# A key-difference product ahead of TensorE's stage step, and its rectifying between two exponentials

### What does this kernel compute?

```python
def bot_attention(x, qkv_w, rw, rh):            # per layer; 4 heads, HD = 16, hw = 1024
    qkv = conv2d(x, qkv_w, 0).reshape(b, 3, HEADS, HD, hw)
    q, k, v = (qkv[:, 0], qkv[:, 1], qkv[:, 2])
    r = (rw + rh).reshape(1, HEADS, HD, hw)
    logits = jnp.einsum('bhdi,bhdj->bhij', q, k + r) * HD ** (-0.5)
    a = jax.nn.softmax(logits, axis=-1)
    out = jnp.einsum('bhij,bhdj->bhdi', a, v)
...
x = x + _L0_conv_ref(_ln_c(x), ...)             # cv1, 2 x (3x3 conv, attention, 1x1 conv), cv2
t = _to_tokens(x)
t = t + _L0_ffn_ref(_ln_t(t), ...)              # top-16 of two key products, top-16 of their sums
```

### Which lines change?

TensorE's list for a tick took the third score product behind the stage step, the row steps and the third shifted product; it now takes it right behind the second score product, in front of the stage step. This holds for all ticks with score products, also for those of the first six attentions. ScalarE rectified that product behind the tick's fourth exponential; it now does so between the third exponential and its own part of the stage step, so ahead of the fourth exponential. The waits inside the functions are as they were.

```diff
@@ ScalarE, the loop over ticks
                 for d in attend_at(tick):
                     exponential(HEADS * d + 2)
+                for n in scores_at(tick)[2:3]:
+                    if rectified(n // 2):
+                        rectify(n // 2)
                 if tick in STAGE:
                     stage(tick, *STAGE[tick])
                 if tick in SPLIT_AT:
                     second_part(*SPLIT_AT[tick])
                 for d in attend_at(tick):
                     exponential(HEADS * d + 3)
-                for n in scores_at(tick)[2:3]:
-                    if rectified(n // 2):
-                        rectify(n // 2)
@@ TensorE, the loop over ticks
                 for n in tiles[1:2]:
                     scores(n)
+                for n in tiles[2:3]:
+                    scores(n)
                 if tick in STAGE:
                     stage(tick, *STAGE[tick])
...
                 for n in rest[2:3]:
                     shifted(n)
-                for n in tiles[2:3]:
-                    scores(n)
```

### What does the profiler show before the change?

The page is one execution under the profiler, slowest core; times in us unless marked ns, Lnnn a source line. Parts: engine busy times, 40 slices in busy tenths (PEclk is TensorE's granted clock), DMA queues, the critical chain, the costliest instruction groups (busy, mean ns, idle before and its releaser), DMA issues.

```text
span 2023.1 us, 30454 instructions
## 1 busy us (share of the span) xinstructions
PE 1576.9 (78%) x7623; PEld 572.9 (28%) x7746; DVE 1455.7 (72%) x8751; ACT 1029.4 (51%) x1935; POOL 600.4 (30%) x1047
## 2 busy tenths in 40 slices
PE   2768997899998888888988788878787867856332
PEld 1422232233333232322332233223232212222111
DVE  3124745566668786678777877887778968899996
ACT  0001662454655665657676757676766654632211
POOL 5010011110121433224342434243423432344443
PEclk9995997999999998899989998999899987976565
DMA  1020211212204030313031302222020020000000
GB/s 42 21 47 27 43 23 46 49 33 58 48 20 82 21 41 6 55 43 71 1 60 42 70 1 42 50 49 43 27 35 32 12 50 6 27 1 11 1 12 11
DMA packets 42729, 68.73 MB, mean 34 GB/s; under 512 B 11092, under 2 KB 17720, under 8 KB 42552
## 3 DMA queue, kind: packets, MB, share of 16 engines
q1 hardware_dynamic: 42552, 66.77, 15.8%
HBM read 43.28 MB, written 22.94 MB: 33 GB/s over the span
## 4 chain that ended last, share of the span: by engine, by line
PE 49%; DVE 30%; ACT 8%; issue 7%; DMA 3%; SPq 2%; another core or an unknown queue 1%; POOL 0%; ACTq 0%; POOLq 0%; DVEq 0%
PE PS L1191 8%; PE PS L1219 7%; PE PS L1209 7%; PE PS L1272 6%; DVE simr L964 4%; DVE srt L969 4%; DVE candr L984 3%; PE PS L1148 3%; ACT P L800 3%; DVE candr L996 3%; DVE srt L958 3%; DVE rel L1020 2%; DMA part_scratch<-parts 2%; DVE top L978 2%; DVE mx L1023 2%
## 5 line engine op out<-in xcount | busy, mean ns | idle before, releaser
L800 ACT ACTIVATE P<-PS 128x512 f32<-128x512 f32 x1024 | 566.7, 595 | 139.2 <-PE PS L1209 108.8
L1209 PE MATMUL PS<-Qs,Ks 128*128 128x512 bf16 x908 | 358.1, 398 | 89.1 <-ACT P L800 86.3
L1191 PE MATMUL PS<-Ks,Qs 128*128 128x512 bf16 x698 | 281.0, 406 | 84.5 <-DVE mx L1020 41.5
L1023 DVE TENSOR_REDUCE mx<-PS 128x1 f32<-128x512 f32 x384 | 247.0, 684 | 136.1 <-PE PS L1191 112.3
L782 ACT ACTIVATE rel<-PS 128x512 f32<-128x512 f32 x320 | 191.3, 598 | 257.3 <-PE PS L1191 253.1
L1020 DVE CUSTOM_DVE_ANT_0 rel<-rel,PS 128x512 f32<-128x512 f32 x320 | 217.2, 679 | 113.6 <-PE PS L1191 75.5
L1219 PE MATMUL PS<-P,vt 128*32 128x512 f32 x2048 | 285.4, 631 | 0.4
L1209 PEld LDWEIGHTS PS<-Qs,Ks 128*128 128x128 bf16 x1024 | 103.5, 102 | 542.5 <-ACT P L800 414.1
L1148 PE MATMUL PS<-sim_w,TC 128*128 128x512 f32 x256 | 168.9, 748 | 58.7 <-ACT sim L755 53.7
L964 DVE MATCH_REPLACE8 simr<-srt,sim 128x64 f32<-128x64 f32 x1024 | 200.2, 208 | 0.0
L1191 PE MATMUL PS<-Kd,Qs 128*128 128x512 bf16 x319 | 128.2, 402 | 39.3 <-ACT P L800 20.1
(11 more groups left out here) (168 smaller groups left out, 2141.7 us busy)
## 6 DMA issues: line engine op xcount, KB each, us to landing
part_scratch<-parts SPq DMA_DIRECT2D x48, 256.0 KB, 2.2
Qs<-part_scratch SPq DMA_DIRECT2D x96, 128.0 KB
Ks<-part_scratch SPq DMA_DIRECT2D x96, 128.0 KB
xc<-in_x SPq DMA_DIRECT2D x8, 512.0 KB, 4.6
t_scratch<-T SPq DMA_DIRECT2D x8, 512.0 KB, 3.0
T_res<-t_scratch SPq DMA_DIRECT2D x8, 512.0 KB, 5.1
X_res<-in_x SPq DMA_DIRECT2D x8, 512.0 KB, 5.8
out_dram<-late SPq DMA_DIRECT2D x16, 256.0 KB, 2.0
```

Source lines behind the costliest of these rows:

```text
L800: act.activation(P[:, d % 2, n % HEADS, :], PS[:, ST[n % 2], :], ACT.Exp, scale=float(HD) ** -0.5).then_inc(p_ready, 1)
L1023: dve.tensor_reduce(mx[:, q % 2, row, kh:kh + 1], PS[:, MX[kh], :], AX.X, ALU.max).then_inc(mx_done, 1)
L1191: pe.matmul(PS[:, MX[kh], :], Qs[o % 2][:, h, q0:q0 + 128], keys_of, start=True, stop=True).then_inc(mx_ready, 1)
L1209: pe.matmul(PS[:, ST[n % 2], :], Ks[s][:, h, 128 * c:128 * c + 128], half_of(Qs[s][:, h, :], half), start=True, stop=True).then_inc(st_rea ...
```

### How long did it take before?

| | |
|---|---|
| time, median of 3 (lowest to highest) | 2024.99 us (2021.5 to 2033.08) |
| the profiled execution: its time, its span | 2024.92 us, 2023.1 us |
| TensorE busy | 1576.9 us (78%) |
| VectorE busy | 1455.7 us (72%) |
| ScalarE busy | 1029.4 us (51%) |
| GpSimd busy | 600.4 us (30%) |
| chain that ended last | PE 49%, DVE 30%, ACT 8%, issue 7% |
| granted TensorE clock, mean | 0.895 of full speed |

### What was expected?

It took late ticks as bound by a TensorE-ScalarE loop through the fourth exponential, and early TensorE as nearly without idle time. Stage steps 64 us plus loop 18 less 27 regained gave 55 us more: 2080 us, range 2030 to 2125.

### Faster or slower?

Run time went up by 2.6%.

The kernel takes 2079.07 us (median of 3; 2076.26 to 2080.94) against 2024.99 us before: a ratio of 1.0255, 95% interval 1.0209 to 1.0301. The profiled execution took 2079.07 us, its span is 2077.3 us.

What follows compares the result with a forecast made beforehand.

Steps and rivals of the forecast that it cites:

- about 0.4 us for each of 160 stage steps: TensorE, ticks with score products: the moved product waits for its bank and delays the stage step, 64 us in all.
- The same step in the late ticks: TensorE, late ticks: the moved product waits for the first rectifying, so the stage step starts about 0.4 us later.
- the rectifying ahead of the fourth exponential lengthens a loop: ScalarE and TensorE, some 60 other late ticks: weighing starts later, about 0.3 us lost each, 18 us.
- 27 us taken back elsewhere: ScalarE: rectifying no longer precedes the next tick's first two exponentials, which helps where it runs late; a third regained.
- The counter-case: Late ticks: the 0.21 us wait ahead of the second rectifying vanishes in 160 ticks, about 1991 us; faster had chance 0.10.

### Why the total came out as forecast, and where its split was wrong

**Main cause.** Every engine walks through the same ticks, each with its own list of steps. The kernel lost 54 us because, in the ticks with the score products of the first six attentions (the early ticks), the third score product was put ahead of TensorE's stage step (a piece of another image's convolution, projections or norms), and there it waits for VectorE's first maximum to free the PSUM bank that both products use; the stage step, for whose inputs the trace shows no wait there, stands behind it in TensorE's list and waits too. With the move made in those early ticks alone the kernel took 2076.16 us, ratio 1.0228; with the product behind the stage step in the same ticks it took 2026.9 us, ratio 0.999. TensorE's waits for those maxima rose from 12.4 to 46.3 us in the traces. In a traced tick the stage step started 1.05 us behind the second score product instead of 0.31, and over all 60 early stage steps this gap grew by 45.9 us, most of the 55.7 us by which the early ticks grew. Another 8.2 us arose in 12 early ticks that have no stage step but row steps or projections behind the moved product.

The Trainium skill, "PSUM — Partial Sum Buffer", section "Engine vs sequencer instructions", says that matmuls start and complete in program order. The trace agrees: the stage step started 0.32 us behind the moved product, at 408.07 after 407.75, and not before it.

**Total: forecast 2080 us, measured 2079.07 us.** That the total came so close is luck: the forecast put about 24 us on the early ticks, which lost about 46 when changed alone, and about 30 on the late ones, those of the last ten attentions (39 and 18 lost, 27 taken back), which came out level: changed alone, with both engines' parts, they gave a ratio of 1.0011 (0.998 to 1.0043). The direction rests on a mechanism that was right for the early ticks only.

**Step: about 0.4 us for each of 160 stage steps, early and late alike.** The mechanism was right in the early ticks, the size was not. By the kernel's tables 60 of the 96 early ticks hold a stage step, so 0.4 us made about 24 us of the sum; with the move in the early ticks alone the loss was about 46 us, or 0.77 us for each of those steps. In the trace of the whole change the steps slipped by as much, from a mean of 0.40 to 1.17 us behind the second score product; the agreement is rough, though, for the 8.2 us above and what the clock cost are in the 46 too, so not all of a slip can have lengthened its tick. The prediction found 0.3 us up to the end of the maximum and had 0.1 us left for the moved product; but the step starts 0.32 us behind the moved product, and the product a little behind the maximum's end.

**The same step in the late ticks: the slip came, its price did not.** There the moved product waits until ScalarE has rectified the tick's first score product, which is in the same bank; 98 late ticks hold a stage step, which made 39 us of the forecast. The steps slipped by a mean of 0.36 us (from 0.57 to 0.93), 35 us in all, close to what was forecast. But with TensorE's part alone in the late ticks the kernel took 2016.61 us, ratio 0.9938 (0.9907 to 0.9968): about 12 us gained. So the step that failed is that a held stage step lengthens a late tick. TensorE's waits in the late ticks fit this. Before, from 700 to 1680 us:

```profile
PE PS L1209 <- ACT P L800: 65.1, 79, 3.1
PE PS L1191 <- DVE mx L1020: 32.4, 48, 1.9
PE PS L1191 <- ACT P L800: 18.5, 17, 4.6
```

With the whole change, from 754 to 1737 us:

```profile
PE PS L1209 <- ACT P L800: 72.1, 94, 4.2
PE PS L1191 <- ACT rel L782: 25.8, 104, 0.3
PE PS L1191 <- DVE mx L1020: 20.1, 37, 2.0
```

The new wait for the rectifying shows as 25.8 us, and others shrank: the three waits before sum to 116.0 us, the three after to 118.0, and the same three with TensorE's part alone to 107.9. (Such rows show a wait smaller than it is, as the last section tells, so the sums are a guide only.) The reading is that a late TensorE waited further down its list anyway, so that being held earlier only moved the wait. The early ticks had less room: TensorE was busy 455 of 500 us there, 904 of 1095 in the late ones. That this is why the same hold costs in one and not in the other is argued, not shown by a run of its own.

**Step: the rectifying ahead of the fourth exponential lengthens a loop (18 us in late ticks without a stage step, 27 us taken back elsewhere).** The loop exists: with ScalarE's part alone, so that the rectifying also had to wait for a product issued after the third shifted product, the kernel took 2180.1 us, ratio 1.0744, and ScalarE stood idle 467.7 us ahead of its rectifyings. With the product early as well that idle time was 197.0 us (253.1 before the change). What ScalarE's new order then costs is the difference between the late change with both parts (ratio 1.0011) and with TensorE's part alone (0.9938): 0.7%, about 15 us, taken across two sets of runs; in the traces the late ticks differ by 9 us (1092.9 against 1083.6). So in the late ticks TensorE's earlier product gave about 12 us and ScalarE's new place took about as much, where the forecast had 39 and 18 us lost and 27 back.

**The counter-case, that ScalarE's waits set the late ticks** and 34 us could be gained, was half right in kind: with TensorE's part alone ScalarE's idle time ahead of the rectifyings fell from 253.1 to 168.9 us, and the kernel gained 12 us. Which of the waits that fell made those 12 us, no run separates.

**What the forecast did not name: the clock.** The mean granted clock of the early ticks fell from 0.93 to 0.88. It is the smaller part of the loss. Leaving the old order in the 17 early ticks without exponentials brought it to 0.92, and the kernel still lost about 35 of the 46 us that the early ticks lost when changed alone. In the traces these two kernels differ by 16.5 us over the early ticks. The ticks with exponentials have the same order in both, and the same slips of their stage steps (33.5 and 33.4 us), yet they took 437.4 us at a granted clock of 0.95 against 429.8 at 0.97; these 7.6 us are seen with no difference but the clock's. The 17 ticks took 111.7 us at 0.66 against 102.8 at 0.69; here 13.3 us of slips went as well, and the runs do not part the two.

The Trainium skill, "TensorE: Matmul & The Clock Gate", section "Terms", puts the penalty at the time spent throttled times the lost share of the pulses. Means of 0.89 and 0.92 over 554 and 538 us are 122 and 86 us at the half level; by the rule, as an estimate, the 36 us between them are worth 18 us. The traces give less: 16.5 us for the clock and the slips of the 17 ticks together, 7.6 us where only the clock differs.

### What carries over to other kernels?

A matmul that shares a bank with a reader belongs in the list where the reader is done, behind independent work that covers the read: here 1.1 us of stage step covered a maximum of 0.68 us, and turning the two round exposed it. Before moving a step that waits, ask how full the engine is in each stretch: the same kind of move cost 0.77 us a step where TensorE was busy 91% of the time, and nothing where it was busy 83%, though the steps slipped in both. A change that touches two engines and two kinds of ticks is worth taking apart: one part here was a gain of 0.6% that another hid.

### What did the runs show of the hardware?

A wait shows smaller on TensorE's matmul rows than it is. Score and shifted products at full clock follow each other 0.22 us apart, but each row lasts 0.38 us, so the row in front covers part of a wait: the moved product came 0.73 us behind the second score product and its row shows only 0.36 us of idle time. So the idle total of such waits (33.9 us more) understates how far the steps behind them slipped (45.9 us); comparing starts does not.

The clock's lower level is easy to see in equal work. The convolution's products in the early ticks, from the timeline of the kernel after, in a stretch where the granted clock was 0.50 of full speed, and of the kernel before, where it was 1.00:

```profile
387.35 7.10 PE L1272 MATMUL PS<-Y,conv_t 65*64 65x512 f32 x16
```

```profile
406.65 4.51 PE L1272 MATMUL PS<-Y,conv_t 65*64 65x512 f32 x20
```

That is 0.44 us a product against 0.23 us. How much of an early stretch runs at that level also varies from run to run: the kernel with only its late ticks changed had 0.91 in its early ticks, which are the same as before:

```profile
140.00:648.00 508.00, 464.00 (x2369) 158.47 (x2412) 302.15 (x591) 234.22 (x439) 66.24 (x64) 0.91 0.19 38
```

Its early ticks took 508.7 us, against 500.1 in the trace of the kernel before; with ScalarE's part alone, which leaves the early ticks as they were too, the clock there was 0.90 and they took 511.3 us. So some us between two traces are the clock of the one execution and not the edit.
